# Attention kernel: the value products of a group's two sequences issued together, one period into the next group, with the turns moved one period on

## The chip, the core and the metric

The kernel runs on one core of a Trainium2 chip. Its time is the device time of one execution in microseconds (us). The core has five engines that each work through their own list of instructions in order and wait for each other by semaphores: TensorE (PE: matrix products and transposes, results into PSUM banks), VectorE (DVE), ScalarE (ACT), GpSimd (POOL) and SyncE (SP, which issues DMAs). PEld is TensorE's loading of weights. A change is worth what it takes from, or adds to, the time of the whole program.

## What is computed

The reference is a decoder of two layers over 32 sequences of 128 tokens with 256 features. Six stages follow one another, each adding to the residual `x`:

```python
x = x + _L0_attn_ref(_layernorm(x, axis=-1), ...)      # stage a0: 16 heads, rotary q and k
x = x + _L0_xattn_ref(_layernorm(x, axis=-1), ...)     # stage b0
x = x + _L0_ffn_ref(_layernorm(x, axis=-1), ...)       # stage c0
x = x + _L1_attn_ref(_layernorm(x, axis=-1), ...)      # stage a1: 16 heads, no bias
x = x + _L1_xattn_ref(_layernorm(x, axis=-1), ctx, ctx, mask, ...)  # stage a2: 16 heads, masked, keys from the context
x = x + _L1_ffn_ref(_layernorm(x, axis=-1), ...)       # stage d1
```

The attention of a0, a1 and a2 is, for each sequence and each head of width 16:

```python
scores = jnp.einsum('bhqd,bhkd->bhqk', q, k) / math.sqrt(Hd)
probs = jax.nn.softmax(scores, axis=-1)
out = jnp.einsum('bhqk,bhkd->bhqd', probs, v)
return out.transpose(0, 2, 1, 3).reshape(B, L, D) @ Wout + bout
```

## The kernel before

The three attention stages are built by one function, `attention_stage`. It works on groups of two sequences (16 groups, G = 0 to 15). A group has eight steps, four for each sequence, and a step is four heads. Every engine's program is a loop over G and over t = 0 to 7 in which conditions on t say what stands where; that order is written by hand and is the order in which each engine executes. TensorE takes two steps at a time, so its loop has four parts, t = 0, 2, 4 and 6. They are called the first, second, third and fourth **period** of a group here.

In each period TensorE issues `scores`: the scores of two steps in one layout (`s1_head`, L1010, into the banks S1) and, for the two steps before those, in the transposed layout and in three passes (`s2_pass`, L1019, into the banks S2). Then `shift_step` (L1064, in a2 L1061) subtracts each row's maximum inside S2. On VectorE `max_step` (L883) reads S1 and gives the maximum; on ScalarE `exp_step` (L776) reads S2 and writes one of eight buffers `probs`. S1 and S2 have two banks each. So `scores` of a period waits at its head for every maximum of the period before (`max_ok`) and, through `exp_ok`, for the exponentials of the two steps whose S2 banks it overwrites.

The value products (`av_step`, L1077) multiply `probs` with the values of one step: four heads side by side in four column strips of TensorE, 16 products for a sequence, into the bank AV of that sequence (B0 for the first, B1 for the second of a group). A row of the trace counts two records for each of these products. After them a chain crosses the engines, once for each sequence: `raw_heads` (ACT, L781) copies the bank, `turn` (PE, L1084, four transposes) turns it to tokens by heads, `normalise` (DVE, L889 and L892) divides by the sum, `turn_back` (PE, L1090, two transposes), `out_high` (ACT, L786) and `out_low` (DVE, L896) split the result, and `output` (PE, L104 into FA, 12 products) projects it. `av_raw`, `inv_den` and `o_tok` have one buffer each.

Beside this, group G prepares the next group's input ("window" w = G + 1): `transposes` of the normalised input in the first period, `queries` in the second, `keys` in the third, `values` in the fourth (each 12 products, L104). In a0 VectorE scales the queries (`scaled` into q32, L901 `a_q`) at t = 3 and the keys (L901 `a_k`) at t = 5; ScalarE makes `take_q` (L792) from q32 at t = 4 and `take_k` (L798) from k32 at t = 6, ahead of the exponential of the same t; VectorE makes `low_q` (L911) at t = 5. The moments for the normalisation of window G + 2 (L167, L170) are taken at t = 3, the normalisation itself (L198) at t = 7. In a1 there is no scaling: `take_q` and `take_k` read the PSUM banks. In a2 queries are scaled, keys are not, the mask is added on TensorE (`mask_step`, L1051), and GpSimd computes the shifts (L738) from the maxima, with the two small operations of `pool_rstd` (L175, L177) between the shift of step 4 and that of step 5.

In the kernel before the value products of B0 stand at the end of their own group's fourth period and those of B1 at the end of the next group's second period. The functions that the diff touches are these:

Of the kernel before, what the change touches and what calls it, by code (L numbers as in the profile page):

```python
# [25 lines left out]
PAIR = 2  # L26
# [5 lines left out]
NQ = H // QH  # L32
STEPS = PAIR * NQ
# [536 lines left out]
def attention_stage(nc, name, before, norm, next_norm, consts, wt, following, spare, context=None, next_context=None, mask_dram=None,  # L570
# [105 lines left out]
    def whole(G):  # L676
        return not isinstance(G, int) or 0 <= G < NG
# [18 lines left out]
    with nc.Block() as block:  # L696
# [72 lines left out]
        def _(act):  # L769
# [13 lines left out]
            def out_high(B, G, b):  # L783
                act.wait_ge(back, B + 1)
                at_least(act, out_full, G)
                act.activation(o_hi[:, b], heads(b), ACT.Copy).then_inc(ohi_ok, 1)  # L786
# [27 lines left out]
            def group(G, parity):  # L814
                w, wp = G + 1, 1 - parity
                for t in range(STEPS):
                    if t in (0, 4) and whole(G - 1):
                        raw_heads((G - 1) * PAIR + t // 4, t // 4)
# [4 lines left out]
                    if has_step(G, t - 2):  # L823
                        exp_step(G, t - 2, parity)
                    if t in (3, 7) and whole(G - 1):
                        out_high((G - 1) * PAIR + t // 4, G - 1, t // 4)
                    if isinstance(G, int) and G + 1 == NG and t == 1:
# [24 lines left out]
        def _(dve):  # L852
# [82 lines left out]
            def group(G, parity):  # L935
                w, wp = G + 1, 1 - parity
                for t in range(STEPS):
                    if has_step(G, t):
                        max_step(G, t)
                    if t in (1, 5) and whole(G - 1):  # L940
                        normalise((G - 1) * PAIR + t // 4, t // 4)
                    if t == 0 and isinstance(G, int) and G < 0:
# [15 lines left out]
                    if cross and t == 2 and isinstance(G, int) and G < 0:  # L958
                        masks()
                    if t in (3, 7) and whole(G - 1):  # L960
                        out_low((G - 1) * PAIR + t // 4, t // 4)
                    if cross and has_window(G) and t == 3:
# [41 lines left out]
        def _(pe):  # L1004
# [176 lines left out]
            def group(G, parity):  # L1181
                for t in range(0, STEPS, 2):
# [6 lines left out]
                    if has_step(G, t - 2):  # L1189
                        shift_step(G, t - 2)  # L1190
                        shift_step(G, t - 1)
                    if t in (0, 4) and whole(G - 1):
                        turn((G - 1) * PAIR + t // 4, t // 4)
                    if t in (2, 6) and whole(G - 1):
                        turn_back((G - 1) * PAIR + t // 4, t // 4)
                    if t == 0 and whole(G - 2):
# [11 lines left out]
                    if t == 6 and isinstance(G, int) and G == NG:  # L1208
                        output(G - 1)
                    if t in (2, 6) and has_step(G, t - 6):  # L1210
                        for u in range(NQ):
                            av_step(G, t - 6 + u, parity)
                    if isinstance(G, int) and G >= following.first:
# [872 lines left out]
```

## Time and profile before

| what | value |
|---|---|
| median of 3 runs | 1392.95 us (1390.52 to 1396.66) |
| profiled execution, its own time | 1392.18 us |
| its span, first to last instruction | 1390.1 us |
| stages in the span | a0 26 to 277, b0 277 to 415, c0 415 to 660, a1 660 to 911, a2 911 to 1216, d1 1216 to 1390 us |
| share of the span in which PE, DVE, ACT, POOL are busy | 95%, 71%, 53%, 33% |
| mean granted TensorE clock | 0.986 of full speed |

An engine is busy while an instruction of its executes; waiting is not counted. The times of the profiled execution are those of one run, and its time lies 2.1 us above its span. In a timeline row the columns are the start in us, the length in us from the first to the end of the last instruction that is merged in the row, the engine, the line, the operation, what is written and read, the shapes, and the count; brackets give the idle time before it and what ended it.

### The profile page before, as it was taken

What the parts mean: (1) busy time and instruction counts of PE and PEld (TensorE: products, weight loads), DVE (VectorE), ACT (ScalarE), POOL (GpSimd) and SP (SyncE); (2) the same over time, 40 slices, a digit from 0 to 9 for tenths busy, and PEclk for the clock granted to TensorE, in tenths of its full rate; (3) what the DMA queues carried; (4) which work ended last, traced back from release to release, by engine and by line L of the source; (5) the groups of instructions that cost most, each with busy time, mean ns of one, the idle gap of its engine ahead of it and who ended that gap; (6) DMA issues with size and microseconds to landing.
All of it is one profiled execution on the core that took longest, in us unless ns stands there. A gap on an engine that the chain in (4) does not pass through costs nothing. (4 is left out here: it accounts for less than half of the span.)

```text
span 1390.1 us, 41799 instructions
## 1 busy us (share of the span) xinstructions
PE 1318.4 (95%) x15764; PEld 1192.3 (86%) x15764; DVE 987.4 (71%) x2431; ACT 732.8 (53%) x1469; POOL 455.0 (33%) x550
## 2 busy tenths in 40 slices
PE   5999999889978999999999999979999999899997
PEld 5899989789968999999899899868888888689997
DVE  5888888556655554554777778767777778768885
ACT  3655555445554544543556556535555556456562
POOL 2212221122221121210000000036555556478884
PEclk9999999999998999999999999999999999999999
DMA  6000000031100000000100000020000000000000
GB/s 233 2 2 0 0 0 2 2 113 38 38 4 28 2 0 0 0 0 3 54 2 0 0 0 1 2 78 17 17 15 15 15 15 2 2 24 23 30 31 31
DMA packets 16622, 29.26 MB, mean 21 GB/s; under 512 B 3632, under 2 KB 7728, under 8 KB 16144
## 3 DMA queue, kind: packets, MB, share of 16 engines
q1 hardware_dynamic: 16528, 27.97, 6.1%
q8 instruction: 64, 1.05, 0.3%
q14 instruction: 30, 0.25, 0.1%
HBM read 23.77 MB, written 4.19 MB: 20 GB/s over the span
## 5 line engine op out<-in xcount | busy, mean ns | idle before, releaser
L883 DVE TENSOR_REDUCE a_row_max<-a_S 128x4 bf16<-128x512 f32 (+1 forms) x384 | 247.1, 684 | 51.0 <-PE a_S L1051 25.5
L776 ACT ACTIVATE a_probs<-a_S 128x512 f32<-128x512 f32 x384 | 209.1, 595 | 117.2 <-PE a_S L1064 60.1
L175 POOL TENSOR_TENSOR all_var_eps<-all_moments,all_ln_eps 128x2 f32<-128x2 f32 x96 | 25.0, 260 | 604.8 <-DVE all_moments L170 604.8
L1019 PE MATMUL a_S<-a_qm_hi,all_odd_split 32*128 32x256 f32 x1536 | 188.5, 303 | 7.4 <-DVE a_row_max L883 5.6
L738 POOL TENSOR_TENSOR a_shifts<-a_add_mask,a_row_max 128x512 bf16<-128x512 bf16 x128 | 135.1, 1071 | 117.1 <-DVE a_row_max L883 117.1
L1019 PEld LDWEIGHTS a_S<-a_qm_hi,all_odd_split 32*128 32x128 f32 x1536 | 132.3, 184 | 41.8 <-issue 26.6
L1010 PE MATMUL a_S<-all_odd_split,a_qm_hi 32*128 32x128 f32 x1536 | 127.8, 285 | 1.7 <-DVE all_odd_weights L996 1.7
L1019 PE MATMUL a_S<-a_qm_lo,all_odd_split 32*128 32x256 f32 x768 | 108.8, 277 | 0.0
L1077 PE MATMUL a_AV<-a_probs,a_v_pad 128*32 128x128 f32 x3072 | 103.8, 276 | 0.0
L1010 PEld LDWEIGHTS a_S<-all_odd_split,a_qm_hi 32*128 32x128 f32 x1536 | 100.7, 186 | 2.7 <-DVE all_odd_weights L996 2.5
L781 ACT ACTIVATE a_av_raw<-a_AV 128x512 f32<-128x512 f32 x96 | 57.6, 600 | 77.0 <-PE a_AV L1077 76.1
L198 DVE TENSOR_SCALAR all_xn<-all_x_res,all_moments,all_rstd 128x256 f32 (+1 forms) x164 | 85.3, 561 | 14.1 <-POOL all_rstd L177 13.3
L104 PE MATMUL c_OUT<-all_odd_split,c_h_hi 128*128 128x256 f32 x512 | 90.3, 277 | 0.9 <-DVE all_x_res L1635 0.9
L1077 PEld LDWEIGHTS a_AV<-a_probs,a_v_pad 128*32 128x32 f32 x3072 | 78.0, 109 | 13.1 <-issue 1.5
L1769 POOL TENSOR_TENSOR d_scaled_hid<-d_hid,all_odd_weights 128x512 f32<-128x512 f32 x64 | 81.5, 1293 | 7.3 <-ACT d_hid L1801 6.3
L104 PE MATMUL a_FA<-all_odd_split 128*128 128x256 f32 x576 | 80.5, 289 | 2.0 <-DVE all_odd_split L896 1.9
L1566 ACT ACTIVATE c_h<-c_HB,all_odd_weights 128x256 f32<-128x256 f32 x128 | 53.8, 472 | 50.0 <-PE c_HB L1674 48.9
L1064 PE MATMUL a_S<-all_neg_ident_b,a_row_max 128*128 128x128 bf16 x1024 | 79.8, 221 | 0.0
L104 PEld LDWEIGHTS c_OUT<-all_odd_split,c_h_hi 128*128 128x128 f32 x512 | 78.5, 188 | 1.0 <-issue 1.0
L896 DVE TENSOR_TENSOR all_odd_split<-a_AV,all_odd_split 128x256 fp32r<-128x256 f32 x96 | 40.7, 424 | 51.3 <-ACT all_odd_split L786 50.4
L177 POOL TENSOR_TENSOR all_rstd<-all_var_eps,all_minus_half 128x2 f32<-128x2 f32 x96 | 73.2, 762 | 7.5
L104 PEld LDWEIGHTS a_FA<-all_odd_split 128*128 128x128 f32 x576 | 71.7, 190 | 2.6 <-DVE all_odd_split L896 2.3
(260 smaller groups left out, 3835.1 us busy)
## 6 DMA issues: line engine op xcount, KB each, us to landing
all_x_res<-in_x SPq DMA_DIRECT2D x8, 512.0 KB, 8.1
all_cx<-in_ctx_turned SPq DMA_DIRECT2D x16, 256.0 KB, 2.8
all_cx<-in_ctx SPq DMA_DIRECT2D x16, 256.0 KB, 2.8
out_x<-all_x_res SPq DMA_DIRECT2D x16, 256.0 KB, 2.0
b_routed_wi<-in_L_ffn_wi_W SPq DMA_DIRECT2D x1, 1024.0 KB, 5.1
b_routed_wo<-in_L_ffn_wo_W SPq DMA_DIRECT2D x1, 1024.0 KB, 7.4
all_even_weights<-in_L_ffn_W_fc SPq DMA_DIRECT2D x1, 1024.0 KB, 5.1
all_even_weights<-in_L_ffn_W_proj SPq DMA_DIRECT2D x1, 1024.0 KB, 6.9
```

What stands on the lines that cost most here:

```text
L104: last = pe.matmul(out, w(k), m(k), start=(k == 0 and n == 0), stop=(k == chunks - 1 and n == 2))
L177: pool.tensor_tensor(self.rstd[:], self.var_eps[:], self.minus_half[:], ALU.pow).then_inc(self.rstd_ok, 1)
L198: last = dve.tensor_scalar(self.xn[:, b, :], self.x(w, b), self.moments[:, b, 0:1], self.rstd[:, b:b + 1], ALU.subtract, ALU.mult)
L738: pool.tensor_tensor(shifts[:, t % 4], add_mask[:], row_max[:, t % 4, :].rearrange("p (h o) -> p h o", o=1).to_broadcast([P, QH, P]), ALU. ...
L776: act.activation(probs[:, t % STEPS, :], S2[t % 2][:], ACT.Exp, scale=DH ** -0.5).then_inc(exp_ok, 1)
L781: act.activation(av_raw[:], AV[b][:], ACT.Copy).then_inc(raw_ok, 1)
L883: dve.tensor_reduce(row_max[:, t % 4, :], S1[t % 2][:].rearrange("p (h k) -> p h k", h=QH), AXX, ALU.max).then_inc(max_ok, 1)
L1010: return pe.matmul(S1[t % 2][:, at * P:(at + 1) * P], qm_hi[parity][strip, c, b, v, :], k_hi[parity][strip, c, tok], start=(not cross or a ...
L1019: pe.matmul(S2[t % 2][:, c * HV * P:(c + 1) * HV * P], k[par][strip, c, tok], q[par][strip, c, b].rearrange("p h t -> p (h t)"), start=(c ...
L1064: last = pe.matmul(part, row_max[:, t % 4, h:h + 1].to_broadcast([P, P]), neg_ident_b[:], start=False, stop=h == QH - 1, skip_group_check= ...
L1077: last = pe.matmul(AV[b][32 * h:32 * h + 32, j * P:(j + 1) * P], v_pad[par][:, b, j * QH + h, :], probs[:, t % STEPS, h * P:(h + 1) * P], ...
L1769: pool.tensor_tensor(half_of(scaled_hid[parity], n), half_of(hid[parity], n), gain_row[:, half * HB_COLS:(half + 1) * HB_COLS], ALU.mult). ...
```

## The change

The value products of both sequences of group G - 1 stand together at the end of group G's first period. Everything behind them moves: `raw_heads` of B0 from t = 0 to t = 2 on ScalarE, `turn` of B0 from the first to the second period on TensorE, `normalise` of B0 from t = 1 to t = 3 on VectorE, `turn_back` of B0 from the second to the third period, `out_high` and `out_low` of B0 from t = 3 to t = 5. For B1 the times of these steps stay as they were; in the third period `turn_back` of B0 now stands ahead of `turn` of B1.

```diff
             def group(G, parity):
                 w, wp = G + 1, 1 - parity
                 for t in range(STEPS):
-                    if t in (0, 4) and whole(G - 1):
+                    if t in (2, 4) and whole(G - 1):
                         raw_heads((G - 1) * PAIR + t // 4, t // 4)
...
-                    if t in (3, 7) and whole(G - 1):
-                        out_high((G - 1) * PAIR + t // 4, G - 1, t // 4)
+                    if t in (5, 7) and whole(G - 1):
+                        out_high((G - 1) * PAIR + t // 7, G - 1, t // 7)
...
-                    if t in (1, 5) and whole(G - 1):
-                        normalise((G - 1) * PAIR + t // 4, t // 4)
+                    if t in (3, 5) and whole(G - 1):
+                        normalise((G - 1) * PAIR + t // 5, t // 5)
...
-                    if t in (3, 7) and whole(G - 1):
-                        out_low((G - 1) * PAIR + t // 4, t // 4)
+                    if t in (5, 7) and whole(G - 1):
+                        out_low((G - 1) * PAIR + t // 7, t // 7)
...
-                    if t in (0, 4) and whole(G - 1):
+                    if t in (4, 6) and whole(G - 1):
+                        turn_back((G - 1) * PAIR + t // 6, t // 6)
+                    if t in (2, 4) and whole(G - 1):
                         turn((G - 1) * PAIR + t // 4, t // 4)
-                    if t in (2, 6) and whole(G - 1):
-                        turn_back((G - 1) * PAIR + t // 4, t // 4)
...
-                    if t in (2, 6) and has_step(G, t - 6):
-                        for u in range(NQ):
-                            av_step(G, t - 6 + u, parity)
+                    if t == 0 and whole(G - 1):
+                        for u in range(STEPS):
+                            av_step(G - 1, u, 1 - parity)
```

TensorE's order in the first period of a steady group of a0, from the last shift to the next period's scores (a_FA is the bank of the output projection, a_FB that of the transposes). Before:

```order
L1064 MATMUL a_S_1<-all_neg_ident_b,a_row_max 128x128 x4
L1084 MATMUL a_AV<-all_ident,a_av_raw 128x128 x4
L104 MATMUL a_FA<-all_odd_split 128x256 x12
L206 MATMUL a_FB<-all_ident,all_xn 128x128 x4
L1019 MATMUL a_S_0<-a_qm_hi,all_odd_split 128x256
```

With the change:

```order
L1064 MATMUL a_S_1<-all_neg_ident_b,a_row_max 128x128 x4
L104 MATMUL a_FA<-all_odd_split 128x256 x12
L206 MATMUL a_FB<-all_ident,all_xn 128x128 x4
L1077 MATMUL a_AV<-a_probs,a_v_pad 32x128 x32
L1019 MATMUL a_S_0<-a_qm_hi,all_odd_split 128x256
```

The turn has left this period, and 32 value products stand at its end; the two blocks of 16 at the ends of the second and the fourth period are gone.

VectorE's order in a steady group of a0, from t = 3 to the scaling of the keys at t = 5 (a_row_max the maxima, a_inv_den and a_o_tok the two parts of `normalise`, the row that writes all_odd_split from a_AV is `out_low`). Before:

```order
L896 TENSOR_TENSOR all_odd_split<-a_AV,all_odd_split 128x256
L901 SCALAR_TENSOR_TENSOR a_q<-a_FA,all_odd_weights 128x256 x2
L167 BN_STATS all_stats<-all_x_res 128x6 x2
L55 MEMSET all_ln_mark 128x1
L170 BN_AGGR all_moments<-all_stats 128x2 x2
L883 TENSOR_REDUCE a_row_max<-a_S_0 128x4
L883 TENSOR_REDUCE a_row_max<-a_S_1 128x4
L889 RECIPROCAL a_inv_den<-a_AV 128x16
L892 TENSOR_TENSOR a_o_tok<-a_AV,a_inv_den 128x256
L911 SCALAR_TENSOR_TENSOR a_qm_lo<-a_q,all_head_mask,a_qm_hi 128x4x128 x2
L901 SCALAR_TENSOR_TENSOR a_k<-a_FB,all_odd_weights 128x256 x2
```

With the change:

```order
L892 TENSOR_TENSOR a_o_tok<-a_AV,a_inv_den 128x256
L901 SCALAR_TENSOR_TENSOR a_q<-a_FA,all_odd_weights 128x256 x2
L167 BN_STATS all_stats<-all_x_res 128x6 x2
L55 MEMSET all_ln_mark 128x1
L170 BN_AGGR all_moments<-all_stats 128x2 x2
L883 TENSOR_REDUCE a_row_max<-a_S_0 128x4
L883 TENSOR_REDUCE a_row_max<-a_S_1 128x4
L889 RECIPROCAL a_inv_den<-a_AV 128x16
L892 TENSOR_TENSOR a_o_tok<-a_AV,a_inv_den 128x256
L896 TENSOR_TENSOR all_odd_split<-a_AV,all_odd_split 128x256
L911 SCALAR_TENSOR_TENSOR a_qm_lo<-a_q,all_head_mask,a_qm_hi 128x4x128 x2
L901 SCALAR_TENSOR_TENSOR a_k<-a_FB,all_odd_weights 128x256 x2
```

`out_low` of B0 has moved from ahead of the scaled queries to a place between the maxima and `low_q`; `normalise` of B0 has come to stand ahead of the scaled queries.

ScalarE's order in a steady group of a0, from t = 4 on (a_av_raw is `raw_heads` of B1, a_qm_hi `take_q`, the row from a_k `take_k`). Before:

```order
L781 ACTIVATE a_av_raw<-a_AV 128x512
L792 ACTIVATE a_qm_hi<-a_q,all_head_mask 128x4x128 x2
L776 ACTIVATE a_probs<-a_S_0 128x512
L776 ACTIVATE a_probs<-a_S_1 128x512
L798 ACTIVATE all_odd_split<-a_k 128x512
L776 ACTIVATE a_probs<-a_S_0 128x512
L776 ACTIVATE a_probs<-a_S_1 128x512
```

With the change:

```order
L781 ACTIVATE a_av_raw<-a_AV 128x512
L792 ACTIVATE a_qm_hi<-a_q,all_head_mask 128x4x128 x2
L776 ACTIVATE a_probs<-a_S_0 128x512
L776 ACTIVATE a_probs<-a_S_1 128x512
L786 ACTIVATE all_odd_split<-a_AV 128x256
L798 ACTIVATE all_odd_split<-a_k 128x512
L776 ACTIVATE a_probs<-a_S_0 128x512
L776 ACTIVATE a_probs<-a_S_1 128x512
```

`out_high` of B0 has come in ahead of `take_k`; the exponentials of steps 4 and 5 stand behind `take_k` in both.

## Rows read from the trace of the kernel before

**Rows 1.** The page's first part: busy us, share of the span, instructions

```profile
PE 1318.4 (95%) x15764; PEld 1192.3 (86%) x15764; DVE 987.4 (71%) x2431; ACT 732.8 (53%) x1469; POOL 455.0 (33%) x550
```

**Rows 2.** Windows of one group: length, busy PE, PEld, DVE, ACT, POOL; PEclk, DMA

```profile
204.74:219.96 15.22, 15.22 (x244) 13.73 (x240) 13.51 (x31) 8.95 (x18) 3.41 (x5) 1.00 0.00 0
783.05:798.42 15.37, 15.37 (x245) 13.86 (x242) 11.99 (x28) 8.93 (x17) 0.89 (x2) 1.00 0.00 0
1063.95:1081.74 17.79, 17.70 (x256) 15.05 (x253) 13.71 (x31) 9.74 (x19) 10.53 (x11) 1.00 0.05 15
```

**Rows 3.** Timeline of PE, one group of a0

```profile
225.09 0.39 PE L1090 MATMUL a_AV<-all_ident,a_o_tok 128*128 128x128 f32 x2
225.23 0.48 PE L104 MATMUL a_FA<-all_xT_hi,all_odd_split 128*128 128x256 f32 x2
...
227.81 0.39 PE L1019 MATMUL a_S<-a_qm_hi,all_odd_split 32*128 32x256 f32 x2
...
234.18 1.08 PE L1077 MATMUL a_AV<-a_probs,a_v_pad 128*32 128x128 f32 x32
235.19 0.38 PE L1019 MATMUL a_S<-a_qm_hi,all_odd_split 32*128 32x256 f32 x2
```

**Rows 4.** The same, its stretch cut in the middle of a block of value products

```profile
226.80 0.64 PE L1077 MATMUL a_AV<-a_probs,a_v_pad 128*32 128x128 f32 x16
```

**Rows 5.** Timeline of DVE, the same group of a0

```profile
219.50 0.42 DVE L896 TENSOR_TENSOR all_odd_split<-a_AV,all_odd_split 128x256 fp32r<-128x256 f32 x1 [0.75 <-ACT all_odd_split L786]
...
226.91 0.88 DVE L901 SCALAR_TENSOR_TENSOR a_q<-a_FA,all_odd_weights 128x256 f32<-128x256 f32 x2
...
228.65 1.26 DVE L883 TENSOR_REDUCE a_row_max<-a_S 128x4 bf16<-128x512 f32 x2
229.82 0.26 DVE L889 RECIPROCAL a_inv_den<-a_AV 128x16 f32<-128x16 f32 x1
...
230.53 1.41 DVE L911 SCALAR_TENSOR_TENSOR a_qm_lo<-a_q,all_head_mask,a_qm_hi 128x512 fp32r<-128x512 f32 x2
231.85 0.87 DVE L901 SCALAR_TENSOR_TENSOR a_k<-a_FB,all_odd_weights 128x256 f32<-128x256 f32 x2
```

**Rows 6.** Timeline of ACT, the same group of a0

```profile
232.75 0.64 ACT L798 ACTIVATE all_odd_split<-a_k 128x512 fp32r<-128x512 f32 x1 [2.01 <-DVE a_k L901]
233.29 1.07 ACT L776 ACTIVATE a_probs<-a_S 128x512 f32<-128x512 f32 x2
```

**Rows 7.** Timelines of PE, DVE and POOL, one group of a2

```profile
1073.13 0.39 PE L1019 MATMUL a_S<-a_qm_hi,all_odd_split 32*128 32x256 f32 x2
...
1074.48 0.61 PE L1061 MATMUL a_S<-all_ident_b,a_shifts 128*128 128x128 bf16 x8
...
1076.89 0.38 PE L1019 MATMUL a_S<-a_qm_hi,all_odd_split 32*128 32x256 f32 x2
...
1078.24 0.88 PE L1061 MATMUL a_S<-all_ident_b,a_shifts 128*128 128x128 bf16 x8
...
1072.50 0.87 DVE L901 SCALAR_TENSOR_TENSOR a_q<-a_FA,all_odd_weights 128x256 f32<-128x256 f32 x2
...
1074.46 1.29 DVE L883 TENSOR_REDUCE a_row_max<-a_S 128x4 f32<-128x512 f32 x2
...
1077.63 1.03 POOL L738 TENSOR_TENSOR a_shifts<-a_add_mask,a_row_max 128x512 bf16<-128x512 bf16 x1
```

**Rows 8.** Waits of PE: who for whom, us in total, times, longest

```profile
PE a_S L1019 <- DVE a_row_max L883: 5.6, 6, 1.8
PE a_S L1019 <- ACT a_probs L776: 1.7, 5, 0.6
```

**Rows 9.** Windows with PE idle, in a2 and at the end of b0

```profile
1182.00:1192.00 10.00, 7.10 (x100) 5.95 (x97) 9.85 (x19) 5.58 (x11) 5.66 (x5) 1.00 0.00 0
407.20:411.20 4.00, 0.52 (x4) 0.20 (x2) 1.98 (x4) 1.64 (x5) 0.00 (x0) 1.00 0.00 0
411.20:424.80 13.60, 9.11 (x37) 7.90 (x37) 3.65 (x19) 1.36 (x3) 2.49 (x2) 0.50 0.26 79
```

## Prediction

> **What bounds the kernel now.** I read the page's busy shares first: PE 95%, no other engine above 71% [rows 1]. That says where to look, and the windows of single groups say how tight it is. In a steady group of a0 PE is busy for all of its 15.22 us and DVE for 13.51 of them; in a1 it is 15.37 of 15.37 with DVE at 11.99; in a2 17.70 of 17.79 with DVE at 13.71 [rows 2]. So the attention stages go at PE's pace, and a0 has a second engine at 89%, with 1.7 us a group to spare. The waits confirm it: over the whole program PE's score products were held up 5.6 us by maxima and 1.7 us by exponentials, on 6 and 5 occasions of 192 periods [rows 8]. The change takes no product away, so what it can win lies in the joints between PE's blocks, and what it can lose lies in DVE and ACT no longer being done when PE comes round. For that I went to the timelines of one group of a0 and laid the three engines side by side.
>
> **The gain: one block instead of two.** A block of value products, 32 records in the trace, takes 1.01 us from its start to the next period's scores (234.18 to 235.19) [rows 3]. Cut in the middle, the same block shows 16 records in 0.64 us against 1.08 for 32, so 16 more records take 0.44 us [rows 3, 4]. One block of 64 then costs 1.01 + 0.88 = 1.89 us where two cost 2.02: 0.13 us a group, 6.2 us over 48 groups. Not less than nothing, and not more than about 0.2 a group, or 9 us. The Trainium skill (TensorEngine Tiling (Array Packing), Key Properties) says that changing the tiling mode drains TensorE; by that rule merging two blocks saves one such change, and the trace agrees with 0.13 us for it.
>
> **The loss in a0.** The periods change length. The first gains a block of 1.89 us and loses a turn. The stretch from the third period's start to the next group's first is now 235.19 - 227.81 = 7.38 us; it loses a block (1.01) and gains a `turn_back` (225.09 to 225.23, 0.14): 6.51 us [rows 3]. In that stretch lies a chain that must be finished before PE may begin the next group's scores. It starts with the scaled queries, which wait for PE's query products. Those end where a block of value products starts today (226.80), and the scaled queries start 0.11 later (226.91) [rows 4, 5]; with the block gone the third period starts there instead. From then on DVE is never idle:
> - scaled queries, moments, two maxima, `normalise` of B1, `low_q`: 226.91 to 231.85, 4.94 us [rows 5];
> - new in between, `out_low` of B0: a row of 0.42, and consecutive DVE instructions overlap by some 0.08, so 0.34 [rows 5];
> - scaled keys, 0.87; 0.03 later `take_k` on ACT (232.75), 0.54 on the exponentials of steps 4 and 5 behind it, 1.07 for the two [rows 5, 6];
> - the signal to PE, which I put at 0.05 (the gap of 0.03 from DVE to ACT is the nearest row).
>
> From the third period's start: 0.11 + 4.94 + 0.34 + 0.87 + 0.03 + 0.54 + 1.07 + 0.05 = 7.95 us, against PE's 6.51. PE waits 1.44 us in every group at the head of the first period, for `exp_ok` of step 5. Today the same chain starts 0.90 us before the third period (226.91 against 227.81), ends at 234.36 and leaves 0.83 us [rows 3, 6]: both the block behind the queries and the block behind the values were its cover, and both go. `normalise` of B0, which moves to t = 3, costs nothing: its turn now stands where `turn_back` stands today (225.09), well ahead of the end of the queries (226.80) for which DVE waits next [rows 3, 4]. The maxima of steps 6 and 7 begin when the keys are scaled (0.87 less the overlap, 0.79) and take 1.26 [rows 5]: done at 0.11 + 5.28 + 0.79 + 1.26 + 0.05 = 7.49. So even without ACT's part PE would wait 0.98; that is the lower bound. What DVE and ACT do behind PE's wait (normalising the input, copying the values) is wanted by PE only late in the first period, which is now longer by a block less a turn.
>
> I count 14 groups with the full chain (G = 1 to 14): 20.2 us. G = 0 has no `normalise` (0.71) and no `out_low` in it, and PE has no turns there: about 1 us. Together 21.2 us, with bounds 15 (1.0 each) and 27 (1.8, if `out_low` or `low_q` must also wait for ACT).
>
> **a1.** Keys are copied from PSUM with no DVE in front, so the exponentials don't hang on DVE. The new tight place is `values`, which waits for `low_q`. From the turn of B0 on DVE has `normalise` twice (229.82 to 230.53, 0.71 each), the moments (1.74 to the first maximum less 0.79 for the queries, 0.95), two maxima (228.65 to 229.82, 1.17), `out_low` (0.34) and `low_q` (1.41), by a0's rows 5.3 us [rows 5]. It can begin about 1.3 us before the third period and waits some 0.6 for S1, so `low_q` is done about 4.6 us into that stretch; PE comes to `values` at 4.9, one set of 12 products (1.57 for the queries, 225.23 to 226.80 [rows 3, 4]) before the stretch ends at 6.51. That is an estimate, but it gives no stall in a steady group. In the groups that also prepare the next stage's weights, of a1 and a2, DVE is fuller: I take 2 us in all, 0 to 6.
>
> **a2.** Here GpSimd stands in the chain. The maxima of steps 4 and 5 start 1.33 us into the third period today (1074.46 against 1073.13), 1.96 us after the scaled queries (1072.50) [rows 7]. With the change the queries end at the period's start, so the scaled queries start at 0.11 and the maxima at 2.07 at the latest, up to 0.74 later than now (less, if DVE idles ahead of them today). GpSimd's shift of step 5 follows at the old distance (1077.63, 3.17 after the maxima). PE already waits for it: the eight shift products of the fourth period take 0.88 us where an undisturbed set takes 0.61 (1078.24 against 1074.48) [rows 7], so 0.27 a group, and every delay of the shift adds to that. PE itself arrives 0.14 later, for the `turn_back`, so the wait grows by 0.60 at most. I take 0.45 for 14 groups, 6.3 us, with bounds 0 and 8.4. The change brings no DMA and moves none.
>
> **The drains.** At a stage's end the last sequence's chain lies open. Now its copy waits until the other sequence's turn has freed `av_raw`, so a copy (0.64 for one of this size [rows 6]) and a turn (twice the two transposes of 0.14 [rows 3]) with their hand-overs come in front of its own: about 1 us a stage, 3 us, with bounds 2 and 5.
>
> **Sum** against the profiled execution's 1392.2 (0.8 below the median of the three runs, whose spread is 6 us): -6.2 + 21.2 + 2 + 6.3 + 3 = +26.3, so **1418.5 us**. With the low bounds -6.2 + 15 + 0 + 0 + 2 it is 1403, with the high ones -6.2 + 27 + 6 + 8.4 + 5 it is 1432.
>
> **Rivals.**
> *No stall, merging alone.* The chain in a0 fits after all, because DVE or ACT get ahead in the longer first period. It decides at 1.44 us: that much the chain must shrink, or the stretch on PE grow. For it: DVE is idle for 1.7 us a group [rows 2]. Against: they can't be moved, since the chain starts with an instruction that waits for PE's queries and has no idle time behind it. It gives 1392.2 - 6.2 = 1386, at best 1383.
> *A weaker stall.* Only a part of the chain binds, or a2 and the drains hide it: 1393 to 1403.
> *The clock falls as well.* A stretch of 10 us in a2 with PE busy for 7.1 kept the clock at 1.00 (2.4 GHz); a stretch after 4 us in which PE was busy for only 0.52 stood at 0.50 (1.2 GHz) [rows 9]. If regular stalls of 1.4 us made the clock fall in every third group of a0, for the third of a group, PE's work there would take 5 us more each time: five times, 25 us, about 1443. The stretch in a2 had longer stalls, and speaks against it. The Trainium skill (TensorE: Matmul & The Clock Gate, HAM oscillation) says that a loop whose bursts of products alternate with waits can drop the clock in each turn; by that rule this rival would hold, and the trace so far doesn't bear it out for waits of this length.
>
> **How the numbers follow.** The forecast, 1403 to 1432, has 0.78; the weaker stall 0.08; merging alone 0.07; the clock or more 0.07. Runs of this kernel differ by about 0.4%, so a difference below 0.5% (7 us) can't be told from none. Slower by over 0.5% (above 1400) holds the forecast, the clock and a third of the weaker case, 0.88; within 0.5% most of the rest, 0.08; faster by over 0.5% (below 1386) 0.04. The range 1403 to 1432 holds 0.78 and suffices.
>
> **What would show it.** Right: groups of a0 start about 16.5 us apart instead of 15.2, those of a1 about 15.2 instead of 15.4, those of a2 about 18.1 instead of 17.8; PE's score products wait for L776 some 15 times, 20 us in all; DVE runs without a gap from the scaled queries to the maxima of steps 6 and 7; a block of 64 records takes 1.9 us to the next scores; the clock stays at 1.00. Wrong: a0's groups at 15.1 (the chain fits), PE's wait named L883 instead of L776 (ACT's part is shorter than I think, 7 us less), stalls at other places such as `values` waiting for `low_q` in a1, or a clock of 0.50 inside a0.

## The result, and the profile after

| what | before | with the change |
|---|---|---|
| median | 1393.20 us (6 runs, 1390.52 to 1396.66) | 1422.38 us (6 runs, 1417.18 to 1424.53) |
| ratio to before | | 1.0205, 95% interval 1.0183 to 1.0227 |
| profiled execution, its span | 1390.1 us | 1420.1 us |
| mean granted TensorE clock in it | 0.986 | 0.978 |

The kernel became 2% slower, 1422 us where 1418.5 were forecast, within the range. The page's first part shows more time for nearly the same work: TensorE's busy time is 4.4 us longer, the span 30 us, so its share falls from 95% to 93% [rows 1].

```profile
PE 1322.8 (93%) x15764; PEld 1202.7 (85%) x15764; DVE 993.8 (70%) x2431; ACT 734.1 (52%) x1469; POOL 450.9 (32%) x550
```

One steady group of a0, of a1 and of a2, in the columns of [rows 2]:

```profile
227.97:244.50 16.53, 15.15 (x241) 13.88 (x240) 13.36 (x29) 8.81 (x17) 3.22 (x4) 1.00 0.00 1
780.00:795.24 15.24, 15.24 (x242) 13.94 (x241) 11.81 (x27) 9.02 (x18) 0.89 (x2) 1.00 0.00 0
1082.00:1099.70 17.70, 17.54 (x254) 15.14 (x252) 14.43 (x32) 9.84 (x19) 10.20 (x12) 1.00 0.06 15
```

a0 went from 15.22 to 16.53 us a group, and TensorE's busy time in it did not grow (15.22 to 15.15): what was added is 1.38 us of waiting. A group of a1 became 0.1 us shorter, one of a2 about as much. The waits of TensorE in a0's steady groups (30 to 269 us) consist of one row, and it is the one that the forecast named, where the whole program had 1.7 us of it in 5 waits [rows 8]:

```profile
PE a_S L1019 <- ACT a_probs L776: 18.9, 15, 1.6
```

The timelines of PE, DVE and ACT around one of these waits (compare [rows 3], [rows 5] and [rows 6]):

```profile
227.97 0.39 PE L1019 MATMUL a_S<-a_qm_hi,all_odd_split 32*128 32x256 f32 x2
...
236.02 0.39 PE L1019 MATMUL a_S<-a_qm_hi,all_odd_split 32*128 32x256 f32 x2 [1.38 <-ACT a_probs L776]
...
239.41 1.96 PE L1077 MATMUL a_AV<-a_probs,a_v_pad 128*32 128x128 f32 x64
241.29 0.38 PE L1019 MATMUL a_S<-a_qm_hi,all_odd_split 32*128 32x256 f32 x2
...
228.08 0.88 DVE L901 SCALAR_TENSOR_TENSOR a_q<-a_FA,all_odd_weights 128x256 f32<-128x256 f32 x2 [0.53 <-PE a_FA L104]
...
229.82 1.29 DVE L883 TENSOR_REDUCE a_row_max<-a_S 128x4 bf16<-128x512 f32 x2
...
231.72 0.41 DVE L896 TENSOR_TENSOR all_odd_split<-a_AV,all_odd_split 128x256 fp32r<-128x256 f32 x1
232.05 1.40 DVE L911 SCALAR_TENSOR_TENSOR a_qm_lo<-a_q,all_head_mask,a_qm_hi 128x512 fp32r<-128x512 f32 x2
233.38 0.87 DVE L901 SCALAR_TENSOR_TENSOR a_k<-a_FB,all_odd_weights 128x256 f32<-128x256 f32 x2
...
231.19 0.39 ACT L786 ACTIVATE all_odd_split<-a_AV 128x256 fp32r<-128x256 f32 x1
...
234.28 0.63 ACT L798 ACTIVATE all_odd_split<-a_k 128x512 fp32r<-128x512 f32 x1 [2.70 <-DVE a_k L901]
234.81 1.07 ACT L776 ACTIVATE a_probs<-a_S 128x512 f32<-128x512 f32 x2
```

From the scaled queries (228.08) to the scaled keys VectorE's rows follow one another, the copied keys and the exponentials come behind them (to 235.88), and TensorE starts at 236.02. The stretch from the third period's start takes 236.02 - 227.97 = 8.05 us, where 7.95 had been worked out. The merged block takes 241.29 - 239.41 = 1.88 us to the next scores, where 1.89 had been.

The other part of the loss lies at the ends of the stages. These windows run from ScalarE's copy of the last values (L812) to the last residual of a1, first in the kernel before, then with the change:

```profile
890.12:912.71 22.59, 19.42 (x324) 16.34 (x323) 12.55 (x27) 10.34 (x20) 0.00 (x0) 1.00 0.01 2
```

```profile
910.18:936.89 26.71, 22.28 (x324) 19.16 (x324) 12.47 (x26) 10.23 (x20) 0.00 (x0) 0.87 0.01 2
```

4.1 us more, with the same 324 matmul records and a granted clock of 0.87 instead of 1.00. The same windows of a0 and a2 grew from 27.60 to 30.82 (clock 0.92) and from 25.72 to 28.52 us (0.95), so the three ends cost 10.1 us between these two executions. Other executions of the same code gave less (see e9).

### The profile page after: what moved, and what is told of

It reads as the page before. It is cut to its first block and busy times, and to the rows that moved or that the text cites. A ratio compares the mean times of both kernels' runs of the same rounds, so it can differ in the third digit from the quotient of the medians.

```text
span 1420.1 us, 41889 instructions
## 1 busy us (share of the span) xinstructions
PE 1322.8 (93%) x15764; PEld 1202.7 (85%) x15764; DVE 993.8 (70%) x2431; ACT 734.1 (52%) x1469; POOL 450.9 (32%) x550
## 5 line engine op out<-in xcount | busy, mean ns | idle before, releaser
L1019 PEld LDWEIGHTS a_S<-a_qm_hi,all_odd_split 32*128 32x128 f32 x1536 | 132.7, 184 | 61.7 <-ACT a_probs L776 18.5
L1077 PE MATMUL a_AV<-a_probs,a_v_pad 128*32 128x128 f32 x3072 | 93.8, 274 | 0.0
L1077 PEld LDWEIGHTS a_AV<-a_probs,a_v_pad 128*32 128x32 f32 x3072 | 80.9, 110 | 8.1 <-issue 7.7
L104 PE MATMUL a_FA<-all_odd_split 128*128 128x256 f32 x576 | 84.3, 298 | 2.6 <-DVE all_odd_split L896 1.9
L1769 POOL TENSOR_TENSOR d_scaled_hid<-d_hid,all_odd_weights 128x512 f32<-128x512 f32 x64 | 81.5, 1294 | 10.1 <-ACT d_hid L1801 9.2
L104 PEld LDWEIGHTS a_FA<-all_odd_split 128*128 128x128 f32 x576 | 75.3, 199 | 3.7 <-DVE all_odd_split L896 2.5
L1019 PEld LDWEIGHTS a_S<-a_qm_lo,all_odd_split 32*128 32x128 f32 x768 | 73.7, 185 | 0.0
L1619 DVE TENSOR_TENSOR c_h_lo<-c_h,c_h_hi 128x512 fp32r<-128x512 f32 x64 | 44.7, 699 | 39.8 <-ACT c_h_hi L1572 39.8
```

Source lines behind the costliest of these rows:

```text
L104: last = pe.matmul(out, w(k), m(k), start=(k == 0 and n == 0), stop=(k == chunks - 1 and n == 2))
L1019: pe.matmul(S2[t % 2][:, c * HV * P:(c + 1) * HV * P], k[par][strip, c, tok], q[par][strip, c, b].rearrange("p h t -> p (h t)"), start=(c ...
L1077: last = pe.matmul(AV[b][32 * h:32 * h + 32, j * P:(j + 1) * P], v_pad[par][:, b, j * QH + h, :], probs[:, t % STEPS, h * P:(h + 1) * P], ...
L1769: pool.tensor_tensor(half_of(scaled_hid[parity], n), half_of(hid[parity], n), gain_row[:, half * HB_COLS:(half + 1) * HB_COLS], ALU.mult). ...
```

## The experiments

All of them compute the whole reference. Times are medians of 5 to 12 runs; the kernel before, run on the same chips, had medians from 1392.6 to 1393.6 us. A group's length is read from one copy of the values (L812 here; the number shifts where a run adds lines) to the next. The 95% intervals of two ratios leave some 4 us open in the difference of two of these kernels, so a difference of 4 us is not told by the times alone; there the rows decide.

### Which stage loses (e1, e2)

`late` chooses in each condition between the new and the old time, for one stage or two:

```diff
+    late = name in ('a0',)          # e2: ('a1', 'a2')
...
-                    if t in (2, 4) and whole(G - 1):
+                    if t in ((2, 4) if late else (0, 4)) and whole(G - 1):
                         raw_heads((G - 1) * PAIR + t // 4, t // 4)
...
```

> The new order in a0 alone, the old one in a1 and a2. Theory (the loss sits in a0, where the chain through VectorE and ScalarE ends 1.44 us after TensorE is ready in each of 14 groups): about 22 us over the kernel before, 1414 to 1416 us, with the groups of a0 16.5 us apart and those of a1 and a2 as before. Rival (a cost of the merging that every group pays alike, such as the longer wait for one bank): a third of the whole loss, about 1403 us.

> The new order in a1 and a2, the old one in a0. Theory: no stall in their steady groups, so only the drains and the groups that prepare weights lose, with the clock that falls there: 5 to 9 us over the kernel before, 1398 to 1402 us; steady groups 15.2 and 17.7 us apart. Rival (cost spread over all groups): two thirds of the loss, about 1412 us. If the losses at the ends of stages are chance, 1390 to 1394 us.

Measured: a0 alone 1418.82 us, ratio 1.0175 (1.0152 to 1.0198), 25 us over before; a1 and a2 alone 1395.5 us, ratio 1.0015 (1.0002 to 1.0028), 2 us over. a0 carries nearly everything, and a cost that every group pays alike is out. a0 came 3 us above the expected 22, a1 and a2 3 us below the 5 that was the least expected. In a0 part of the difference is the clock: in this profile it fell in three groups, which took 18.04 us each where the groups beside them took 16.5 to 16.8.

### The chain in a0, link by link (e3 to e6)

e3 puts the copied keys on ScalarE behind the exponentials:

```diff
-                    if has_window(G) and t == 6:
+                    if has_window(G) and t == 6 and not rope:
                         take_k(w, wp)
                     if has_step(G, t - 2):
                         exp_step(G, t - 2, parity)
+                    if has_window(G) and t == 7 and rope:
+                        take_k(w, wp)
```

> The changed kernel, in a0 the copy of the scaled keys on ScalarE behind the exponentials of steps 4 and 5 instead of ahead of them. Theory (two chains, the exponentials' of 7.95 us and the maxima's of 7.49 us against 6.51 us of TensorE): the first falls away, the second binds, the wait goes from 1.44 to about 1.0 us a group and its name from the exponentials to the maxima; 6 to 7 us less than the changed kernel, about 1416 us. Rival (the exponentials alone are late): the whole stall goes, about 1401 us. Rival (VectorE's whole load is the bound, not this chain): no change, 1422 us.

Measured: 1411.18 us, ratio 1.0128 (1.0108 to 1.0147), 11 us less than the changed kernel; steady groups 16.22 us (median) where the changed kernel has 16.59. The wait in the timeline of PE now names the maxima, at the length that the forecast gave as its lower bound (0.98):

```profile
231.76 0.39 PE L1021 MATMUL a_S<-a_qm_hi,all_odd_split 32*128 32x256 f32 x2 [1.05 <-DVE a_row_max L885]
```

So two ends of one chain stood behind each other, as told; the exponentials alone were not the cause. The profile gives 0.37 us for 14 groups, 5 us, and its own execution is 6 us shorter than the changed kernel's (1415.54 against 1421.84 us); the rest of the 11 us isn't traced to a group.

e4 takes the moments out of the chain and puts them into VectorE's idle time ahead of the second period's maxima:

```diff
-                    if has_norm(G) and t == 3 and not (isinstance(G, int) and G < 0):
+                    if has_norm(G) and t == (1 if name in ('a0',) else 3) and not (isinstance(G, int) and G < 0):
                         moments_of(w + 1)
```

> The changed kernel, in a0 the moments of the next window on VectorE at t = 1 instead of t = 3, that is in its idle time ahead of the second period's maxima and no longer between the scaled queries and the third period's maxima. VectorE's work is the same. Theory (the chain that starts with the scaled queries is too long): both its ends come 0.95 us earlier, the wait falls from 1.44 to about 0.5 us a group, 13 us less than the changed kernel, about 1409 us. Rival (VectorE's load in the group is the bound): no change, 1422 us.

Measured: 1412.61 us, ratio 1.0140 (1.0121 to 1.0160). The median looks like a hit (10 us less), the profile says it is a miss: steady groups of 16.49 us instead of 16.59, 0.1 us where 0.95 was expected. The waits of a0 fall only from 18.9 to 16.4 us, and the profiled execution, at 1417.66 us, is 4 us shorter than the changed kernel's; most of the 10 us isn't found in any group. VectorE's and PE's rows show why:

```profile
226.03 0.88 DVE L901 SCALAR_TENSOR_TENSOR a_q<-a_FA,all_odd_weights 128x256 f32<-128x256 f32 x2 [0.53 <-PE a_FA L104]
...
229.55 0.42 DVE L896 TENSOR_TENSOR all_odd_split<-a_AV,all_odd_split 128x256 fp32r<-128x256 f32 x1 [0.62 <-ACT all_odd_split L786]
...
233.87 0.39 PE L1019 MATMUL a_S<-a_qm_hi,all_odd_split 32*128 32x256 f32 x2 [1.28 <-ACT a_probs L776]
```

VectorE gets to `out_low` of the first sequence sooner and then waits 0.62 us for ScalarE's `out_high`. That one stands behind two masked copies of the queries and two exponentials, and these hang on the same scaled queries. From the scaled queries to `out_low` it takes 229.55 - 226.03 = 3.52 us, in the changed kernel 231.72 - 228.08 = 3.64. So a second chain ran through ScalarE and was almost as long as VectorE's: there `out_high` ended at 231.58, 0.14 us ahead of `out_low`. Taking the moments away only laid it bare.

e5 therefore moves both splits of the first sequence to t = 7, on top of e4; e6 adds the edit of e3:

```diff
-                    if t in (5, 7) and whole(G - 1):
-                        out_high((G - 1) * PAIR + t // 7, G - 1, t // 7)
+                    if name == "a0" and t == 7 and whole(G - 1):
+                        for b in range(PAIR):
+                            out_high((G - 1) * PAIR + b, G - 1, b)
+                    if name != "a0" and t in (5, 7) and whole(G - 1):
+                        out_high((G - 1) * PAIR + t // 7, G - 1, t // 7)
```

(and `out_low` in the same way).

> The kernel of the run with earlier moments, and in a0 also the two splits of the first sequence's result (on ScalarE and VectorE) at t = 7 instead of t = 5. Theory (with the moments gone VectorE waited 0.6 us for ScalarE's split, which stands behind the exponentials; so two chains were equally long and removing VectorE's 0.95 us gave almost nothing): with both moved the scaled keys end 5.1 us into the stretch and the exponentials behind the copied keys 6.8 us, against 6.5 us of TensorE; the wait is about 0.3 us a group, steady groups of a0 15.4 us apart, 14 to 16 us less than the changed kernel, 1406 to 1408 us. Rival (VectorE's load, or something else in the group, is the bound): groups stay at 16.4 us, about 1412 us.

> The same, and the copied keys on ScalarE behind the exponentials as well. Theory: the maxima end 6.3 us into the stretch, the copied keys, now held by ScalarE's own order, 6.6 to 6.7 us, against 6.5 us of TensorE: a wait of 0.1 to 0.2 us a group, groups of a0 15.1 to 15.3 us apart, 16 to 18 us less than the changed kernel, about 1404 us. Rival (the load): groups above 16 us.

Measured: e5 1401.89 us, ratio 1.0057 (1.0040 to 1.0074), 20 us less than the changed kernel, more than the 14 to 16 expected; steady groups 15.36 us, expected 15.4, and a wait of 0.24, expected about 0.3:

```profile
219.56 0.39 PE L1025 MATMUL a_S<-a_qm_hi,all_odd_split 32*128 32x256 f32 x2 [0.24 <-ACT a_probs L776]
```

e6 1399.83 us, ratio 1.0058 (1.0039 to 1.0077), steady groups 15.41 us. With e5 TensorE's waits in a0's steady groups go from 18.9 us in 15 to 1.2 us in 4. That bears out the two ways of the chain, since VectorE's and ScalarE's work in a group is the same in e3 to e6 as in the changed kernel; their load as a bound is out. What the moved splits give without the moved moments was not run. That e6 gains nothing over e5 was not expected (15.1 to 15.3): a wait of up to 0.2 us, in 9 groups, stays that the profile puts down to nothing ("issue"), and what it is stays open.

### GpSimd in a2 (e8, e11)

```diff
-                    if has_norm(G) and t == 4:
+                    if has_norm(G) and t == (5 if name in ('a2',) else 4):
                         norm.pool_rstd(pool, G + 2)
```

> The changed kernel, in a2 GpSimd's two small operations for the next window's normalisation behind the shift of step 5 instead of ahead of it. The forecast had this shift later by the queries' delay and the growth did not come. Theory (the step 'every delay of the shift adds to TensorE's wait' holds, only the delay was wrong, since the small operations took less time): the shift comes about 0.9 us earlier, the wait of about 0.25 us a group in the shift products goes, steady groups of a2 17.4 instead of 17.65 us apart, 3 to 4 us less. Rival (TensorE's slower shift products have another cause): no change in a2, 1422 us.

> The kernel before, with GpSimd's two small operations behind the shift of step 5 in a2 and nothing else. Theory (TensorE's eight shift products took 0.88 us instead of 0.61 because they wait for this shift, in the kernel before too): steady groups of a2 17.5 instead of 17.77 us apart, 3 to 4 us less, 1389 to 1391 us. Rival: 1393 us.

Measured: 1418.46 us in the changed kernel (1.0185, 1.0165 to 1.0204), 4 us less; 1389.6 us in the kernel before (0.9981, 0.9966 to 0.9996), 3 us less. Steady groups of a2 are 17.37 us instead of 17.61 to 17.71, and 17.49 instead of 17.77. The shift products of the fourth period, in the changed kernel and in e8:

```profile
1101.12 0.84 PE L1061 MATMUL a_S<-all_ident_b,a_shifts 128*128 128x128 bf16 x8
```

```profile
1100.88 0.61 PE L1061 MATMUL a_S<-all_ident_b,a_shifts 128*128 128x128 bf16 x8
```

The shift came some 0.9 us earlier and took away the 0.23 us that the eight products waited for it, so TensorE does wait for this shift, in both kernels. The forecast's rule that a delay of the shift adds to this wait is borne out from this side alone: no run made the shift later. The delay that the forecast put in was not there.

### The ends of the stages (e7, e9)

e7 gives the last group of a stage the old order, e9 the last three:

```diff
+    def closing(G):
+        return isinstance(G, int) and G + 1 == NG          # e9: G + 3 >= NG
...
-                    if t in (2, 4) and whole(G - 1):
+                    if t in (0 if closing(G - 1) else 2, 4) and whole(G - 1):
                         raw_heads((G - 1) * PAIR + t // 4, t // 4)
...
+                    if t == 6 and closing(G):
+                        for u in range(NQ):
+                            av_step(G, u, parity)
```

In e7 the second sequence's products stay in the first period behind the last group; in e9 they stand at the end of the second again.

> The changed kernel, but in the last group of each attention stage the first sequence's products, turns and splits stand where the kernel before has them. Theory (the drains cost about 3 us a stage, three times what was forecast, since the last sequence's chain waits for the first one's copy and the clock falls while TensorE waits): 7 to 10 us less than the changed kernel, 1412 to 1415 us, each stage 2.5 to 3 us shorter at its end. Rival (the later ends come from the last full groups and the clock, not from the chain's order): under 3 us, about 1420 us.

> The changed kernel, with the old order for the sequences of the last three groups of each attention stage (products, turns, splits where the kernel before has them), the new order for all others. Theory (the run with the old order in the last group alone gave back 4 us of some 11; what is left lies in the groups ahead of it: in the last group, which has no window to prepare, the merged products leave the second and third period almost without work, TensorE waits there and the clock falls): 8 to 10 us less than the changed kernel, 1412 to 1414 us, and the stretch from the last values to the last residual of a1 back from about 26 to 23 us, that of a2 from 28 to 26 us. Rival (the clock at the stages' ends falls for another reason): 4 us less, 1418 us, as with the last group alone.

Measured: e7 1418.28 us, ratio 1.0183 (1.0167 to 1.0200), 4 us less, which the two intervals don't tell from none: the expectation (7 to 10) failed, the chain of the last sequence is not the whole of it. e9 1413.2 us, ratio 1.0156 (1.0138 to 1.0173), 9 us less, as expected. The end of a1, e7 and then e9:

```profile
909.07:933.90 24.83, 21.04 (x324) 17.74 (x324) 12.55 (x27) 10.12 (x20) 0.00 (x0) 0.91 0.01 2
```

```profile
911.81:934.37 22.56, 19.39 (x324) 16.33 (x323) 12.55 (x27) 10.34 (x20) 0.00 (x0) 1.00 0.01 2
```

With the old order in three groups the window is back to its 22.59 us and to a clock of 1.00. One execution tells little of such a window, though, since the clock falls in it in some executions and not in others, with either order. Here are e6, which has the new order in a1, and e11, which has the old one:

```profile
893.09:917.06 23.97, 19.53 (x324) 16.61 (x324) 12.47 (x26) 10.23 (x20) 0.00 (x0) 1.00 0.01 2
```

```profile
890.39:914.19 23.80, 20.64 (x324) 17.47 (x323) 12.54 (x26) 10.35 (x20) 0.00 (x0) 0.93 0.01 2
```

At a clock of 1.00 the new order takes 23.97 and 23.99 us in a1 (e6, e5), the old one 22.56 to 22.59 (before, e9, e10): 1.4 us. Over all profiles but that of e7 a1's window is 23.97 to 26.71 us in the seven with the new order there and 22.56 to 23.84 in the six with the old one. The means of new and old differ by 2.1 us in a1, 2.1 in a2 and 2.7 in a0 (there the new order stands unrepaired in three profiles), about 7 us together, where the two executions above gave 10.1. What the new order adds is seen in the changed kernel's last group of a1:

```profile
917.90 0.38 PE L1019 MATMUL a_S<-a_qm_hi,all_odd_split 32*128 32x256 f32 x2 [0.60 <-ACT a_probs L776]
...
920.46 0.39 PE L1019 MATMUL a_S<-a_qm_hi,all_odd_split 32*128 32x256 f32 x2 [0.38 <-ACT a_probs L776]
...
922.95 0.38 PE L1019 MATMUL a_S<-a_qm_hi,all_odd_split 32*128 32x256 f32 x2 [0.73 <-ACT a_probs L776]
...
933.93 2.93 PE L104 MATMUL a_FA<-all_even_split,all_odd_split 128*128 128x256 f32 x12 [0.93 <-DVE all_odd_split L896]
```

The last group prepares no window, so its periods hold no projections; the value products were what filled the second and the fourth. With these gone TensorE waits at the head of three periods in a row, where the kernel before waits at one:

```profile
900.04 0.38 PE L1019 MATMUL a_S<-a_qm_hi,all_odd_split 32*128 32x256 f32 x2 [0.60 <-ACT a_probs L776]
```

The two further waits (0.38 and 0.73) are 1.1 of the 1.4 us at full clock. In this execution the clock is then granted at half:

```profile
923.37:926.78 3.41, 3.41 (x26) 3.19 (x23) 0.26 (x1) 1.09 (x2) 0.00 (x0) 0.50 0.00 0
```

The three waits stand at the same lengths in all seven profiles, but a fall comes right behind them in two alone (the changed kernel and e3). The clock falls a second time inside the last chain, where the output products take 2.93 us; in e9, at full clock, the same 12 take 1.69. This second fall isn't the new order's own: in e11 and e12, with the old order there, these products take 2.93 us too. So the emptied periods are shown, and that the clock costs more with the new order is seen in the means alone; what decides on a fall in one execution stays open.

### Everything repaired, and the best of it (e12, e10)

e12 joins e6, e9 and e8; e10 has e8's edit and the old order in a0 and for the last three groups.

> The new order in all three stages with every repair: in a0 the moments at t = 1, the splits of the first sequence at t = 7 and the copied keys behind the exponentials; the old order for the last three groups of each stage; in a2 the small operations behind the shift. Theory (the 29 us are the stall of a0, about 20, and the stages' ends, about 9, and nothing else): the run with the three repairs of a0 (1400 us) less 8 for the ends and 4 for the shift, 1387 to 1390 us, at the level of the kernel before or a little under it. Rival (the new order has a further cost in every group): 1394 us or more.

> The old order in a0 and for the last three groups of a1 and a2, the new one for the other groups of a1 and a2, and GpSimd's two small operations behind the shift of step 5 in a2. Theory: only the gains are left, 0.1 us a group from the merging in a1 and a2 and 0.3 us a group of a2 from the shift: 5 to 7 us less than the kernel before, 1386 to 1389 us. Rival (the merging gains nothing once the ends are as before): 1390 us, the same as the kernel before with the shift alone.

Measured: e12 1389.72 us, ratio 0.9988 (0.9976 to 1.0000); e10 1388.94 us, ratio 0.9971 (0.9956 to 0.9985). e12 stands level with e11, the kernel before with the shift repaired (1389.6): with the stall and the ends repaired, the sum of what is left of the 29 us is near nothing. That is a balance of small terms: a0's steady groups still take 15.41 us against 15.21 in e11, and a1's and a2's are shorter by the merging. A further cost of 2 or 3 us would not be seen. e10 stands 0.7 us below e11, which these runs don't separate. In the groups the merging is seen: 15.24 instead of 15.34 us in a1 and 17.37 instead of 17.49 in a2 (e10 against e11).

## Why the prediction was right, point by point

**The merged block.** 0.14 us a group, where 0.13 was forecast: 1.88 us to the next scores instead of twice 1.01, and a1's groups 0.10 shorter (15.34 to 15.24). The Trainium skill (TensorEngine Tiling (Array Packing), Key Properties) says that a change of tiling mode drains TensorE; the trace agrees with 0.1 us a group, which holds one change of mode less; no run parts this from what else a merged block saves.

**The stall in a0.** The mechanism, its place, its releaser and its size held: 1.38 us in the row, 18.9 us over 15 waits, where 1.44 and 21.2 were forecast, and the second end of the chain stood where the lower bound had it (e3). What the forecast missed is that VectorE was not the only way from the scaled queries to the scaled keys. ScalarE's way through the masked queries, two exponentials and `out_high` was 0.14 us shorter (e4). For the sum that did not matter, for a repair it decides.

**a1.** No stall in a steady group, as forecast; the one wait of `values` for `low_q` that is left between 686 and 910 us has 0.5 us.

**a2.** Here a step failed: "GpSimd's shift of step 5 follows at the old distance (1077.63, 3.17 after the maxima)". The scaled queries start 0.11 us into the third period, as worked out, and the maxima 1.85 us into it, 0.52 later than before; 2.07 had been given as the latest:

```profile
1095.79 0.39 PE L1019 MATMUL a_S<-a_qm_hi,all_odd_split 32*128 32x256 f32 x2
...
1097.64 1.29 DVE L883 TENSOR_REDUCE a_row_max<-a_S 128x4 f32<-128x512 f32 x2
...
1099.68 0.70 POOL L177 TENSOR_TENSOR all_rstd<-all_var_eps,all_minus_half 128x2 f32<-128x2 f32 x1
1100.35 1.16 POOL L738 TENSOR_TENSOR a_shifts<-a_add_mask,a_row_max 128x512 bf16<-128x512 bf16 x1
```

But the shift followed 2.71 us after the maxima (1100.35 - 1097.64), since the operation between, L177, took 0.70 us instead of 1.16. The wait did not grow (0.84 us for the eight products against 0.88 [rows 7]), so the term of 6.3 us was 0, and a2's groups stand 17.6 to 17.7 us apart, where 18.1 had been expected. That TensorE waits for this shift held (e8, e11).

**The ends.** The term for the drains was too small: 3 us, where the windows differ by 10.1 in the two executions and by 7 in the means of all profiles, and e9 gives 9.2 back by the medians. At full clock the end of a1 is 1.4 us longer and that of a2 1.1 (26.78 in e6, 25.72 before), near the 1 us a stage that was forecast, but by another way: most of it in a1 is the emptied periods of a last group without a window, not the order of the last chain. What the half clock adds there was put at nothing. Of the 2 us for the groups that prepare the next stage's weights 0.8 is seen: the last but one of a2 takes 19.24 us instead of 18.46, while its last, 21.34 us here and 20.11 before, takes 21.29 and 21.61 in e11 and e1, which have the old order there.

**The clock.** The rival held in a small part. After most of the waits the clock stayed at 1.00; in the profiled execution it fell once inside a0, 1.4 us after the end of one of them (184.66), for the stretch

```profile
186.09:189.50 3.41, 3.41 (x18) 3.19 (x16) 2.21 (x5) 1.08 (x2) 0.03 (x1) 0.50 0.00 0
```

and that group took 18.05 us where its neighbours took 16.5 to 16.8, about 1.4 us, where the rival had put 5 on one fall. The profiles of e1 and e9 have three such groups, those of e7 and e8 one. These nine falls came 1.0 to 1.7 us after waits of 1.44 to 1.65 us; the waits of 1.25 to 1.39 us, and those of e3 and e4 (at most 1.3), had none behind them, and most of the longer ones had none either. The Trainium skill (TensorE: Matmul & The Clock Gate, HAM oscillation) describes a loop in which bursts of products alternate with waits for DMA, longer than the waits here, and the clock drops in each turn. With the waits of this case it dropped in 1 to 3 of some 14 turns, so the forecast's "by that rule this rival would hold" stretched the page too far.

**The sum.** Forecast +26.3, measured +29.2. That they lie so near is in part luck: the 6.3 us of a2 that did not come stand against ends that cost 4 to 7 us more than their 3. Between the two profiled executions, whose spans lie 30.0 us apart, the groups of a0 from the first copy of the values to the last took 18.5 us more (18.9 of stalls and 1.4 for the clock, less the merging), those of a1 1.5 less and those of a2 0.2 more (the steady ones less, the last two 2.0 more). The three ends took 10.1 more. That is 27.3; nearly all of the rest lies where the change touches nothing and executions differ: from the last residual of a2 to the end 176.65 us here, 173.9 before, 172.3 in e6.

## What to carry to other kernels

Before a block is moved, ask what waits behind its old place: 1 us of products was the cover of a chain that ran across two engines with 0.83 us to spare. When a chain is shortened on one engine, look first for a second way of the same length through another, or the gain will be 0.1 us instead of 0.95. And look at the last groups by themselves: a block that only fills time in a steady group can be the only work there is in the last. Read such a stretch in several executions before putting a price on it, for its clock can differ from one to the next.

## What the runs showed of the hardware

GpSimd's operations and the two instructions of VectorE's `low_q` (L911) mostly take longer where they overlap in time in a2. Before, L177 started 0.15 us behind the first of them (1076.51 against 1076.36) and took 1.16 us, the two of `low_q` 0.74 and 0.75. With the change `out_low` came in ahead of `low_q`, and L177 started 0.19 us ahead of it (1099.68 against 1099.87) and took 0.70. The first instruction of `low_q` kept its 0.74 us beside it; the second started 0.18 us behind the shift that follows L177 and took 1.53:

```profile
1100.35 1.16 POOL L738 TENSOR_TENSOR a_shifts<-a_add_mask,a_row_max 128x512 bf16<-128x512 bf16 x1
...
1099.87 0.74 DVE L911 SCALAR_TENSOR_TENSOR a_qm_lo<-a_q,all_head_mask,a_qm_hi 128x512 fp32r<-128x512 f32 x1
...
1100.53 1.53 DVE L911 SCALAR_TENSOR_TENSOR a_qm_lo<-a_q,all_head_mask,a_qm_hi 128x512 fp32r<-128x512 f32 x1
```

It ended 0.55 us after the shift (1102.06 against 1101.51). In e8 and e11 the first instruction of `low_q` started within a shift; it took 1.13 and 1.46 us and again ended 0.55 us after it, and L177, started behind the second one, took 1.09 in both. The groups of instructions over the whole program (total us and mean ns behind the bar), of the kernel before and then of the changed one:

```profile
L177 POOL TENSOR_TENSOR all_rstd<-all_var_eps,all_minus_half 128x2 f32<-128x2 f32 x96 | 73.2, 762 | 7.5
...
L911 DVE SCALAR_TENSOR_TENSOR a_qm_lo<-a_q,all_head_mask,a_qm_hi 128x512 fp32r<-128x512 f32 x64 | 46.2, 763 | 1.7 <-ACT a_qm_hi L792 1.7
```

```profile
L177 POOL TENSOR_TENSOR all_rstd<-all_var_eps,all_minus_half 128x2 f32<-128x2 f32 x96 | 67.2, 700 | 7.5
...
L911 DVE SCALAR_TENSOR_TENSOR a_qm_lo<-a_q,all_head_mask,a_qm_hi 128x512 fp32r<-128x512 f32 x64 | 56.3, 921 | 1.7 <-ACT a_qm_hi L792 1.7
```

L177 became 6 us shorter in all and `low_q` 10 us longer. The Trainium skill (SBUF — State Buffer, SBUF: two separate sides) says that of a VectorE operation with two SBUF inputs and a GpSimd operation the one that starts first holds a port pair for its whole length and the other is blocked. The trace agrees for L177 behind `low_q` and for `low_q` within a shift, and not for the first instruction of `low_q` beside L177, which kept its 0.74 us. No run here took the operations apart, so that this is the cause of L177's 0.70 us is argued, not shown.
